# Two graph layers over one 3327-node adjacency: row-end, norm, copy and score steps placed elsewhere in the engines' orders

## What was changed

Four moves. (1) In the attention blocks, ScalarE's copy of the turned row, its tanh, gate and copy steps, and VectorE's and TensorE's steps that go with them stand at other units u; the layer-norm step and the second layer's first copy of a pair come one block later in the list, and `turn1` stands at the end of a block on TensorE. (2) The scales of the weights are computed before the first norms. (3) The diagonals and the score factors of the first stage are made on GpSimd (`score_parts`) in place of VectorE. (4) ScalarE's `left` stands behind `leaky` in the first stage, and the warm-up matmuls and some `pooled` steps are placed anew.

```diff
--- before.py
+++ after.py
@@ -328,6 +328,17 @@
                 pool.wait_ge(vplus, n + 1)
                 pool.tensor_tensor(rstd[:, a:b], ve[:, a:b], halfs[:, 0:b - a], ALU.pow).then_inc(rstd_ok, 1)
 
+            def score_parts(i):
+                pool.wait_ge(srw_ok, i + 1)
+                tiles = slice(2 * i, 2 * i + 2)
+                if i >= 1:
+                    pool.wait_ge(wide, i)
+                for e in range(2):
+                    ins = pool.tensor_scalar(diag[:, e], ident[:], srw[:, 2 * i + e, 3:4], None, ALU.mult)
+                ins.then_inc(diag_ok, 1)
+                pool.tensor_scalar(sr99[:, tiles], srw[:, tiles, 0], 1.0 - SLOPE, None, ALU.mult).then_inc(sr99_ok, 1)
+                pool.tensor_scalar(sr01[:, tiles], srw[:, tiles, 0], -SLOPE, None, ALU.mult).then_inc(sr99_ok, 1)
+
             def gate_columns(i):
                 pool.wait_ge(srw_ok, i + 1)
                 pool.wait_ge(winv_ok, 1)
@@ -350,6 +361,7 @@
             load_adj(0, 1)
             loads = {4: (1, 0), 5: (1, 1), 9: (2, 0), 10: (2, 1)}
             for s in range(PAIRS):
+                score_parts(s)
                 if s in (0, 1, 4):
                     inv_stds({0: 3, 1: 4, 4: 5}[s])
                 gate_columns(s)
@@ -533,9 +545,10 @@
                     expo(0, s - 4)
                 if s < PAIRS:
                     first_halves(s)
-                    left(s)
                 if 0 <= s - 3 < PAIRS:
                     leaky(0, s - 3)
+                if s < PAIRS:
+                    left(s)
                 if s == 5:
                     first_weights(2)
             act.wait_ge(sl_ok, PAIRS)
@@ -545,23 +558,26 @@
 
             for m in range(1, PAIRS):
                 for u in range(PAIRS + 1):
-                    if u == 6:
+                    if u == 1 and m >= 2:
+                        norm1(m - 2)
+                    if u == 6 and m >= 3:
+                        first_halves1(m - 3)
+                    if u == 7:
                         half_tanh(m - 1)
-                    if u == 8:
+                    if u == 9:
                         gate_exp(m)
-                    if u == 10:
+                        if m >= 2:
+                            turned1(m - 2)
+                    if u == 12:
                         gated_b(m)
-                    if u == 5 and m >= 2:
-                        turned1(m - 2)
-                    if u == 11 and m >= 2:
-                        first_halves1(m - 2)
                     if u < PAIRS:
                         leaky(m, u)
                     if u >= 1:
                         expo(m, u - 1)
-                norm1(m - 1)
+            norm1(LAST - 1)
+            first_halves1(LAST - 2)
+            half_tanh(LAST)
             turned1(LAST - 1)
-            half_tanh(LAST)
             first_halves1(LAST - 1)
             norm1(LAST)
             turned1(LAST)
@@ -742,17 +758,18 @@
 
             pe.wait_ge(consts, 5)
             keep_busy(16)
+            turn_weights()
+            keep_busy(10)
+            spread_weights(0, 3, 1)
+            keep_busy(10)
             turn(0)
-            turn_weights()
-            keep_busy(12)
+            keep_busy(6)
             turn(1)
-            keep_busy(8)
-            spread_weights(0, 3, 1)
-            keep_busy(8)
             project(0)
-            keep_busy(8)
             for s in range(PAIRS):
                 dense(s)
+                if s < 2:
+                    keep_busy(4)
                 widen(s)
                 if s + 2 < PAIRS:
                     turn(s + 2)
@@ -776,29 +793,27 @@
                     unit(m, u)
                     if u >= LAG:
                         neighbours(m + 1, u - LAG)
-                    if m >= 2 and u == 1:
-                        turn1(m - 2)
-                    if m >= 2 and u == 7:
+                    if m >= 2 and u == 11:
                         dense1(m - 2)
                 for u in range(PAIRS - LAG, PAIRS):
                     neighbours(m + 1, u)
+                turn1(m - 1)
 
             for u in range(PAIRS):
                 unit(LAST, u)
                 if u >= 4:
                     pooled(0, u - 4)
-                if u == 1:
-                    turn1(LAST - 2)
-                if u == 7:
+                if u == 11:
                     dense1(LAST - 2)
+            pooled(0, 9)
             turn1(LAST - 1)
-            pooled(0, 9)
-            pooled(0, 10)
-            for u in range(3):
+            for u in range(4):
                 pooled(1, u)
             dense1(LAST - 1)
-            for u in range(3, 11):
+            for u in range(4, 10):
                 pooled(1, u)
+            pooled(0, LAST - 2)
+            pooled(1, LAST - 2)
             turn1(LAST)
             pooled(0, LAST - 1)
             pooled(1, LAST - 1)
@@ -891,16 +906,6 @@
                 taken = pw[:, 0:12].rearrange("p (e k) -> p e k", k=6)
                 dve.tensor_tensor(srw[:, 2 * i:2 * i + 2, :], taken,
                                   bass.AP(bias6[:].tensor, 0, [[6, P], [0, 2], [1, 6]]), ALU.add).then_inc(srw_ok, 1)
-                dve.tensor_scalar(sr99[:, 2 * i:2 * i + 2], taken[:, :, 0], 1.0 - SLOPE, None,
-                                  ALU.mult).then_inc(sr99_ok, 1)
-                dve.tensor_scalar(sr01[:, 2 * i:2 * i + 2], taken[:, :, 0], -SLOPE, None,
-                                  ALU.mult).then_inc(sr99_ok, 1)
-                dve.wait_ge(srw_ok, i + 1)
-                if i >= 1:
-                    dve.wait_ge(wide, i)
-                for e in range(2):
-                    ins = dve.tensor_scalar(diag[:, e], ident[:], srw[:, 2 * i + e, 3:4], None, ALU.mult)
-                ins.then_inc(diag_ok, 1)
 
             def second_halves(i):
                 for e in range(2):
@@ -1010,18 +1015,18 @@
                 dve.tensor_copy(w6[:, 1:3, :], rows[:, :, 2:4]).then_inc(w6_ok, 1)
                 dve.wait_ge(w6_ok, 2)
 
-            row_stats(0)
-            row_stats(1)
-            minus_mean(0)
-            minus_mean(1)
             gate_weights()
             dve.wait_ge(wsg_in, 32)
             largest(0, 3, 1)
+            row_stats(0)
+            scales(0, 3, 1)
+            minus_mean(0)
+            row_stats(1)
             score_weights()
-            scales(0, 3, 1)
-            turned_second(0)
+            minus_mean(1)
             second_weights(0)
             second_weights(1)
+            turned_second(0)
             row_stats(2)
             row_stats(3)
             turns = {3: (0, 0), 4: (0, 1), 7: (1, 0), 8: (1, 1)}
@@ -1059,27 +1064,29 @@
                         row_sums(m - 1)
                         if m == 1:
                             turn_adj(2, 1)
-                    if u == 6 and m >= 2:
-                        turned_second1(m - 2)
-                    if u == 7:
+                    if u == 6:
                         gate_args(m)
-                        if m + 2 < PAIRS:
-                            turn_adj(m + 2, 0)
+                    if u == 7 and m >= 3:
+                        second_halves1(m - 3)
+                    if u == 8 and m + 2 < PAIRS:
+                        turn_adj(m + 2, 0)
                     if u == 9:
                         gates(m)
+                    if u == 10:
                         row_stats1(m - 1)
-                    if u == 11:
+                        if m >= 2:
+                            turned_second1(m - 2)
+                    if u == 12:
                         minus_mean1(m - 1)
-                    if u == 12 and m >= 2:
-                        second_halves1(m - 2)
                     mask(m, u)
                     split(m, u)
                 if m + 2 < PAIRS:
                     turn_adj(m + 2, 1)
+            row_sums(LAST)
+            second_halves1(LAST - 2)
             turned_second1(LAST - 1)
-            row_sums(LAST)
+            row_stats1(LAST)
             second_halves1(LAST - 1)
-            row_stats1(LAST)
             minus_mean1(LAST)
             turned_second1(LAST)
             second_halves1(LAST)
```

## The computation

```python
def _L0_gnn_ref(x, adj_a, adj_b, W_sa, a_sa, W_gcnb, b_gcnb, Wa, ba, Wb, bb):
    type_sum_a = adj_a @ x
    type_sum_b = adj_b @ x
    attn_a = jax.nn.sigmoid(jnp.concatenate([type_sum_a, x], axis=1) @ Wa.T + ba)
    attn_b = jax.nn.sigmoid(jnp.concatenate([type_sum_b, x], axis=1) @ Wb.T + bb)
    h = x @ W_sa
    Hd = h.shape[1]
    s_left = h @ a_sa[0, :Hd]
    s_right = h @ a_sa[0, Hd:]
    scores = s_left[:, None] + s_right[None, :]
    e = jnp.where(adj_a != 0, jnp.exp(-jax.nn.leaky_relu(scores, 0.01)), 0.0)
    attn = e / (jnp.sum(e, axis=1, keepdims=True) + 1e-05)
    x_a = attn @ h
    x_b = adj_b @ (x @ W_gcnb) + b_gcnb
    return jax.nn.sigmoid(attn_a * x_a + attn_b * x_b)

def _L1_gnn_ref(x, adjacency, node_degree, W, b):
    a_hat = adjacency + jnp.eye(n, dtype=adjacency.dtype)
    dinv = jax.lax.rsqrt(node_degree)
    a_norm = dinv * a_hat * dinv
    pooled = a_norm @ x + x
    return jax.nn.relu(pooled @ W + b)

deg = jnp.maximum((adj != 0).astype(jnp.float32).sum(-1), 1.0)
h = jnp.maximum(_layernorm(x, axis=-1), 0.0)
x = x + _L0_gnn_ref(h, adj, adj, ...)
h = jnp.maximum(_layernorm(x, axis=-1), 0.0)
x = x + _L1_gnn_ref(h, adj, deg[..., None], L1_gnn_W, L1_gnn_b)
```

## The kernel as it stood

| what | before |
|---|---|
| median of three runs | 709.06 us |
| profiled execution: own time, span | 712.7 us, 710.9 us |
| TensorE matmul busy | 630.8 us (89%), 5335 instructions |
| VectorE busy | 442.2 us (62%) |
| ScalarE busy | 364.9 us (51%) |
| GpSimd busy | 237.1 us (33%) |
| chain that ended last | PE 52%, ACT 20%, DVE 17%, issue 8%, DMA 1% |

### Its profile

The page is one execution under the profiler, slowest core; times in us unless marked ns, Lnnn a source line. Parts: engine busy times, 40 slices in busy tenths (PEclk is TensorE's granted clock), DMA queues, the critical chain, the costliest instruction groups (busy, mean ns, idle before and its releaser), DMA issues.

```text
span 710.9 us, 13491 instructions
## 1 busy us (share of the span) xinstructions
PE 630.8 (89%) x5335; PEld 523.4 (74%) x5335; DVE 442.2 (62%) x921; ACT 364.9 (51%) x877; POOL 237.1 (33%) x326
## 2 busy tenths in 40 slices
PE   5879999997979797979797989798999979999994
PEld 4456778876868686868686867676777868888884
DVE  3688757986868686868686868685756333132221
ACT  2467757575858585858585848484846200000000
POOL 3326233432323232324241417421212344342422
PEclk9899999999999999999999999999999989999998
DMA  8808363754444453545454443400001055555631
GB/s 207 155 1 188 104 95 47 162 142 61 124 63 126 62 132 58 124 66 128 67 116 77 106 88 45 52 2 1 1 1 47 1 203 184 169 172 167 181 105 30
DMA packets 38550, 68.63 MB, mean 97 GB/s; under 512 B 3159, under 2 KB 30809, under 8 KB 37079
## 3 DMA queue, kind: packets, MB, share of 16 engines
q0 software_dynamic: 28544, 22.15, 21.4%
q1 hardware_dynamic: 7906, 41.68, 18.0%
q10 hardware_dynamic: 2037, 3.94, 2.2%
HBM read 67.74 MB, written 22.15 MB: 126 GB/s over the span
## 4 chain that ended last, share of the span: by engine, by line
PE 52%; ACT 20%; DVE 17%; issue 8%; DMA 1%; SPq 0%; POOL 0%; DVEq 0%; ACTq 0%; POOLq 0%
DVE Z L934 8%; ACT Z L473 8%; ACT Z L482 8%; PE accA L739 7%; PE accA L738 7%; PE accA L667 6%; PE accA L666 6%; PE accE L687 4%; PE accE L689 4%; PE accE L688 4%; PE accE L738 3%; PE accE L739 3%; DVE adjT L926 2%; ACT ub L495 2%; PE tp L594 2%
## 5 line engine op out<-in xcount | busy, mean ns | idle before, releaser
L687 PE MATMUL accE<-HI,Z 128*128 128x257 f16 x676 | 185.1, 274 | 50.9 <-DVE E L940 48.9
L934 DVE TENSOR_TENSOR Z<-adjT,Z 128x512 f32<-128x512 bf16 x169 | 130.3, 771 | 103.5 <-ACT Z L482 102.2
L689 PE MATMUL accE<-HI,E 128*128 128x257 f16 x676 | 184.0, 272 | 0.0
L688 PE MATMUL accE<-LO,Z 128*128 128x256 f16 x676 | 183.9, 272 | 0.0
L667 PE MATMUL accA<-LO,adjT 128*128 128x258 f16 x676 | 153.6, 272 | 0.0
L666 PE MATMUL accA<-HI,adjT 128*128 128x258 f16 x676 | 153.5, 272 | 0.0
L482 ACT ACTIVATE Z<-Z,sr 128x256 f32<-128x256 f32 x338 | 150.5, 499 | 0.2
L473 ACT ACTIVATE Z<-LO,sr 128x256 f32<-128x256 f32 x338 | 150.6, 499 | 0.0
L940 DVE TENSOR_TENSOR E<-Z 128x512 bf16<-128x512 f32 x169 | 125.6, 743 | 5.8
L687 PEld LDWEIGHTS accE<-HI,Z 128*128 128x128 bf16 x676 | 65.7, 97 | 79.6 <-DVE E L940 68.0
L738 PE MATMUL accA<-HI,adjT 128*128 128x257 f16 x468 | 103.5, 273 | 0.0
(11 more groups left out here) (116 smaller groups left out, 790.0 us busy)
## 6 DMA issues: line engine op xcount, KB each, us to landing
adjT_store<-adjT SPq DMA_DIRECT2D x11, 1664.0 KB, 6.7
adjT<-adjT_store SPq DMA_DIRECT2D x11, 896.0 KB, 4.7
stage<-in_adj_dram POOLq DMA_DIRECT2D x48, 192.0 KB, 5.1
adjT<-adjT_store SPq DMA_DIRECT2D x11, 768.0 KB, 6.3
stage<-in_adj_dram POOLq DMA_DIRECT2D x36, 224.0 KB, 7.9
out_dram<-late ACTq DMA_DIRECT2D x12, 256.0 KB
stage<-in_adj_dram POOLq DMA_DIRECT2D x12, 223.5 KB, 9.4
xs<-in_x_dram SPq DMA_DIRECT2D x5, 256.0 KB, 5.3
```

The source lines that it names most:

```text
L687: pe.matmul(dst[:, 0:D + 1], zhi, HI[:, t, 0:D + 1], start=(t == 0), stop=False)
L688: pe.matmul(dst[:, 0:D], zhi, LO[:, t, 0:D], start=False, stop=False)
L689: ins = pe.matmul(dst[:, 0:D + 1], zlo, HI[:, t, 0:D + 1], start=False, stop=(t == TILES - 1))
L934: dve.tensor_tensor(Z[:, n % RING], rows, Z[:, n % RING], ALU.mult).then_inc(mask_ok, 1)
```

## On the chip

The edit saved 8.4% of the run time.

| | before | after |
|---|---|---|
| median | 709.08 us (709.0 to 711.53, 4 runs) | 649.81 us (648.59 to 651.36, 4 runs) |
| ratio | | 0.9158, 95% interval 0.9127 to 0.9188 |
| span of the profiled execution | 710.9 us | 647.1 us |
| first row sums, start of the span to it | 126.5 us | 128.1 us |
| first to last row sums (12 distances) | 426.6 us | 360.0 us |

The three lower rows cut the span at the first and the last execution of the row-sum step, which both kernels run once a block. They place the difference: 66.6 us were won in the twelve distances between row sums, and 1.6 us and 1.2 us were lost ahead of them and behind them; 66.6 - 1.6 - 1.2 = 63.8 us, the difference of the spans. The profiled execution of the kernel before was a long one, 712.7 us against a median of 709.1, which fits a slower first stage, as the last experiment shows; by the medians the whole gain is 59.3 us.

The account below looks back on a forecast made before the run. The prediction took blocks to be held at 36.0 us by a loop of waits starting on ScalarE, with TensorE not full. 709 - 56 (blocks) - 2 (start) = 651 us, with VectorE friction 653 us, range 643 to 669.

Parts of the forecast that it names:

- the missing 6 us: Attention blocks: 36.0 us against about 30.0 us at TensorE's pace, starting with ScalarE's 7.0 us stop at the turned row's copy.
- the ring: Attention blocks: the ring of 8 allows the copy at slope 9 only once unit 1 is done, so it can't wait.
- The gate waits: Attention blocks: gate arguments come one unit earlier, their exponential and use later, so those waits vanish; no separate size given.
- The next bound: Attention blocks: VectorE needs 27.8 us, under TensorE's 30.0, but has its own stops; 30.7 us a block was taken.
- the term: Between blocks 2 and 12: about ten and a half distances gain 5.3 us each, 56 us.
- The first stage: Start of the kernel: weights' scales come earlier and VectorE loses the diagonals, an estimated 2 us gained.
- The risk that the prediction named: Start of the kernel: GpSimd's transfer issues ahead of some diagonals, a risk to the estimated 2 us gain.
- The sum: Whole kernel: 709 - 56 - 2 = 651 us; with some friction on VectorE, 653 us.
- 2 us of friction: VectorE: some friction moves the forecast from 651 to 653 us.
- The strongest way to a slower end: Whole kernel: blocks stay locked at 36 us and diagonals wait, about 10 us in all, to 719 us; chance of slower 0.03.
- Its second half: Slower end, first stage: the diagonals wait behind GpSimd's transfer issues; about 10 us in all for the slower end.
- Its first: Slower end, attention blocks: they stay locked at 36 us by VectorE's fixed order, now stopping at gate arguments.

Follow-up runs that it names:

- the last experiment: The changed kernel with its whole first stage as before (weights, warm-up, diagonals on VectorE, score copy ahead of the slope): 643.47 us, ratio 0.9083.

## Review

### Why the prediction was right, and where it was not

The forecast was 653 us, in a range of 643 to 669 us; 649.81 us was measured, against 709.08 us before. The main cause of the gain is that in the attention blocks ScalarE no longer stops at its copies of the second layer for work that TensorE does only some units later. With the second layer's steps alone put back where they stood, 55.5 of the 66.6 us that the blocks had won were lost. Between the first and the last of the 13 row-sum steps, one a block, the kernel needs 360.0 us now and needed 426.6 us before.

**Which stop held the block.** The prediction laid the missing 6 us of each 36.0 us block on ScalarE's 7.0 us wait at the copy of the turned row, which stood ahead of slope 5 while the transposes stood behind unit 1, and said that the copy could not wait at its new place. In the kernel after that wait is 4.6 us, once, against 85.0 us in 13 before. (Ahead of slope 9 the ring vouches only for unit 0, not for unit 1 as the prediction had it; the transposes now stand ahead of unit 0, so nothing hung on it.) With only the transposes and this copy put back, ScalarE waited 7.5 us there, a block took 34.3 us against 30.33, and the blocks lost 40.5 of the 66.6 us. So the mechanism holds for the larger part. It was not the whole: the copy behind the dense step was not in the sum. The kernel before hardly shows a wait there (4.7 us in two), as the gate stops hid it: with the chain at its old place and the gate steps new it is 39.5 us in 13. With only the dense step and this copy put back ScalarE waited 7.0 us at it in each block and the blocks lost 14.1 us; TensorE's wait for the dense step's second operand, which that edit adds, was 7.9 us.

With the whole chain of the second layer put back the kernel took 709.9 us, the same as before within its interval. That does not mean that nothing else counts: its blocks were still 11.1 us shorter than before, and the new first stage took time back.

**The gate waits.** The prediction said that these waits vanish too, and gave them no sum of their own. They do vanish, but with the chain at its new place they were nearly worthless: put back alone, they cost 5.1 us in the twelve distances between row sums. ScalarE's busy 24.3 us in a block and its waits of 2.8, 2.0 and 1.4 us come to 30.5 us, hardly more than TensorE's own time for a block. While the chain is at its old place they are worth more, 426.6 - 415.5 = 11.1 us, probably as ScalarE then has no time to spare.

**The next bound.** The prediction put a block at 276 matmuls x 0.109 us = 30.0 us by TensorE's pace and at 30.7 us with stops on VectorE. Measured: 30.33 us, and TensorE full, 40.0 of 40 us busy. VectorE did not become the bound, but came near it: it was busy 27.6 us a block (a mean of 36.3 in 40 us from 180 to 420 us), where the prediction had 27.8, and from 230 to 261 us its waits are 1.8 us in sum.

**How many blocks.** Here the sum failed in size. It took 10.5 distances at 5.3 us, 56 us, from block 2 on. There are twelve, with a gain of 66.6 / 12 = 5.55 us in the mean. The last ten gained 54.7 us, close to the term; the first two, which it left out, went from 31.4 and 36.3 us to 28.3 and 27.5 us and gained 11.9 us. The term was 10.6 us too small.

**The first stage.** Here the sign was wrong. The prediction expected 2 us gained from scales made earlier and a VectorE without diagonals. With the whole first stage put back the kernel took 643.5 us, and with only the diagonals and score factors back on VectorE 644.0 us: moving them to GpSimd costs about 5 us. The risk that the prediction named, diagonals behind GpSimd's transfer issues, is what the chain of waits shows for the first pair: it starts at 24.84 us, behind a power and four transfer issues that began at 21.36 us. Besides, each diagonal takes 0.608 us there against 0.278 us, and TensorE's waits for them in the first 60 us are 5.7 us against 2.8 us with them back on VectorE. VectorE's relief bought nothing that these runs show. From 60 to 100 us it had room anyway (28.1 of 40 us busy) and TensorE was full (40 of 40); from 40 to 60 us VectorE went from 19.0 to 15.0 us busy of 20, but TensorE stayed at 15.1 and 15.3.

**The sum.** The forecast took off 56 + 2 us and added 2 us of friction, 56 us in all. By the ratios, all moves but those of the first stage gained (1 - 0.9083) x 709 = 65.0 us, and the first stage took 5.3 us of it back, 59.7 us in all. Two misses of opposite sign bring the forecast within 3.2 us; the mechanism put it in the range, and luck put it that close.

**The strongest way to a slower end** kept the blocks at 36 us by VectorE's fixed order and charged 10 us for the diagonals. Its second half came, at half the price. Its first did not: from 230 to 261 us VectorE waited 0.6 us for gate arguments and not at all at the row sums, and a block took 30.33 us.

What stays open: why TensorE's clock falls to its lower level at another point of the first stage in each run, which of the reasons makes the stop behind the dense step, at slope 11, cheaper than the one at slope 5, and the 1.2 us behind the last row sums. None of them was tried.

### What to carry to other kernels

Where several engines run fixed lists over a ring of buffers, compare for each cross-engine step its place in the consumer's list with its place in the producer's: with a ring of 8, ScalarE comes to a step ahead of slope u only once TensorE has done unit u - 9, so such a step finds everything ready that TensorE does up to there. Placed so, the copy of the turned row waited 4.6 us in the whole kernel, while ahead of slope 5, with its transposes behind unit 1, it took 3 to 4 us from each block. What a stop costs is not told by its length: 7.5 us cost 40.5 us in the blocks and 7.0 us cost 14.1 us. That this depends on whether TensorE slows down right behind the stop fits the order of the lists, but was not tried by itself. A stop can also hide behind another and show only when that one is gone. Before a small step moves to another engine, look at what stands ahead of it in that engine's list and whether the engine that it leaves was the bound there.

### What the runs showed of the hardware

Some of VectorE's steps took longer while GpSimd worked beside them, in both kernels; the new order changed which ones. VectorE's and then GpSimd's timeline of the kernel after (start us, us, line, operation):

```profile
204.30 1.65 DVE L945 TENSOR_TENSOR E<-Z 128x512 bf16<-128x512 f32 x1
...
211.23 0.69 DVE L945 TENSOR_TENSOR E<-Z 128x512 bf16<-128x512 f32 x1
...
217.25 1.65 DVE L945 TENSOR_TENSOR E<-Z 128x512 bf16<-128x512 f32 x1
```

```profile
203.58 1.82 POOL L382 TENSOR_TENSOR wm<-wm,ub 128x512 f32<-128x512 f32 x1
...
216.77 1.58 POOL L389 TENSOR_TENSOR xs<-xs,wx 128x512 f32<-128x512 f32 x1
```

The same subtraction took 0.69 us while GpSimd did no arithmetic and 1.65 us both times that GpSimd ran an addition of two tensors beside it. Both long ones ended 0.55 us after the end of GpSimd's addition (205.95 against 205.40 us, 218.90 against 218.35), which looks as if the subtraction had stood until the addition was done rather than run slowly beside it. Over the whole kernel its mean went from 743 to 832 ns, 169 x 89 ns = 15 us; but the multiplication by the adjacency, which in the kernel before took 1.30 us beside such an addition at 239.73 us and 0.68 us without, went from 771 to 712 ns, 10 us less. Of 169 each, 14 subtractions and 23 multiplications took 1 us or more before, 21 and 11 after. So about 5 us were added in sum. They fell on VectorE, while TensorE stayed full in the blocks. GpSimd's one-input step on wx went from a median of 617 ns to 1042 ns; that VectorE's steps beside it are the reason is likely, but no run shows it by itself. The "GPSIMD Engine Reference" of the Trainium skill, section "Key points", says that GpSimd shares its SBUF interfaces with VectorE and that they contend when a VectorE instruction has two SBUF inputs; the subtraction reads both of its inputs from SBUF, and the trace agrees with 0.69 and 1.65 us.
